# A four-layer graph network: edge tiles as they lie in place of edges sorted by the kernel

### What is the reference?

```python
src = src[argsort(dst)]; dst = dst[argsort(dst)]      # in setup_inputs
def reference(x, src, dst, edge_attr_32, edge_type_8, ...):
    h = relu(layernorm(x))                 # L0: messages with edge features
    msg = relu(h[src] + edge_attr @ We + be)
    h = h + segment_sum(msg, dst)
    x = x + relu(batchnorm(relu(h @ W1 + b1) @ W2 + b2))
    h = relu(layernorm(x))                 # L1: two graph convolutions
    ...                                    # each: segment_sum((h @ W)[src] * dinv[src] * dinv[dst], dst)
    h = relu(layernorm(x))                 # L2: two layers with 8 relations
    for l in range(2):                     # transformed: 8 tables, one for each edge type
        agg = segment_sum(transformed[etype, src] * edge_norm, dst)
        h = agg + h @ loop_w[l] + bias[l]  # relu between the layers
    x = x + h
    h = relu(layernorm(x))                 # L3: ten steps with the same edges, from dst to src
    for _ in range(10):
        out = segment_sum(out[dst] * w, src) * 0.9 + h * 0.1
    return x + out / theta
```

### What was edited?

The sort, the scatter and the records in DRAM are gone. A tile is 128 consecutive edges of the input (782 tiles), and since the edges are expected in order of target, a path of at most 830 pairs of a tile and a target block (padded to 832) covers them: one step of the path goes to the next tile or to the next block. Edge features are read in place, and `edge_attr @ We` is made in the stage of the sums, slot by slot of eight tiles. Each pair has one code matrix for all source blocks: seven source groups share one number of 24 bits, as digits of three bits, and ScalarE takes the digits apart once for each target block (49 times). The sums by target of L0 go into the same PSUM cell as the counts. The gathers of L0 and L2 go over 782 tiles, with a ring of 72 tiles in place of 32, and the sums go over 832 pairs. A flag (the sum of all counts is not 100,000, or a number is over 24 bits) is read when the fast path has ended; where it is set, a general path computes everything again from the input. The program of L0 and of all gathers is unrolled.

```diff
+TL = EC + 1
+CHUNKS = -(-TL // P)
+TP = CHUNKS * P
+BEYOND = 2.0 * NB * P
...
-T = 832
-assert T >= E // P + NB and T % (2 * GT * SLOTS) == 0
...
+GS = -(-TL // GT)
+PAIRS = 832
+PS = PAIRS // GT
+assert TL + NB - 1 <= PAIRS and PAIRS % (4 * GT) == 0
+ROUNDS = PS // 4
+FULL_ROUNDS = GS // 4
+RING = 72
+AHEAD = 2 * GT
+assert RING >= NB - 1 + GT + AHEAD and RING % GT == 0 and GS > 4 * FULL_ROUNDS
...
-            def scatter_dst(slot, number):
-                pool.wait_ge(staged, number)
-                begin()
-                for c in range(MC):
-                    pool.indirect_dma_start(out=rec_dst, out_offset=at(ap=stage_pos[:, slot, c:c + 1], axis=0),
-                                            in_=stage[:, slot, c, :], in_offset=None).then_inc(scattered[slot], 16)
...
+            def gather_all(n, source, index):
+                for G in range(GS):
+                    need = PAIRS * n + max(0, G * GT - AHEAD)
+                    if need:
+                        pool.wait_ge(pairs_done, need)
+                    for t in range(G * GT, G * GT + tiles_of(G)):
+                        pool.indirect_dma_start(out=row_at[:, t % RING, 0:D], out_offset=None, in_=source,
+                                                in_offset=at(ap=index[:, t:t + 1], axis=0)).then_inc(gathered[G % 4], 16)
...
+            pool.wait_ge(rows_kept, 2)
+            pool.wait_ge(pairs_known, 1)
+            pool.wait_ge(table_out, 16)
+            gather_all(0, table, row_src)
+            for l in range(2):
+                relations_written(l)
+                gather_all(1 + l, table_rel, row_rel)
...
-            def keep_cells(row, parity):
-                ends = limits_of(act, cell_ends, row * SG, SG, 1, PAIRS + PAIR_RING)
-                for g in range(SG):
-                    q = row * SG + g
-                    at = 2 * ((parity + g) % IN_FLIGHT)
-                    cell = cell_sums[:, at:at + 2, 0:HALF]
-                    act.wait_ge(pairs_done, ends[g])
-                    act.wait_ge(cell_out[g], row * 16 + 16)
-                    act.sem_inc(begun, 1)
-                    nc.scalar.copy(cell_st[g].rearrange("p (b n) -> p b n", n=HALF), cell,
-                                   saturate=False).then_inc(cell_kept, 1)
-                    nc.scalar.activation(cell, cell, ACT.Relu, bias=minus[:, 0:1],
-                                         accum_out=over[:, bass.ds(q, 1)]).then_inc(cells_free, 1)
-                    act.wait_ge(cell_kept, q + 1)
-                    act.dma_start(counts_T[g, :, bass.ds(row * GC, GC)], cell_st[g].bitcast(U8)).then_inc(cell_out[g], 16)
...
+            def keep_block(b, end):
+                cell = psum[:, b % IN_FLIGHT * CELL:b % IN_FLIGHT * CELL + GC]
+                sums_of = psum[:, b % IN_FLIGHT * CELL + GC:b % IN_FLIGHT * CELL + GC + RS]
+                st = cell_st[b % 2]
+
+                def lift(shift, to):
+                    nc.scalar.activation(lifted[to], cell, ACT.Copy, scale=float(2 ** shift)).then_inc(lifts, 1)
+
+                def digits(number, of, byte, n, to, top=False):
+                    act.wait_ge(lifts, 4 * b + number)
+                    given = lifted_bytes[of][:, :, byte:byte + n].rearrange("p n k -> p k n")
+                    if top:
+                        return nc.scalar.copy(st[:, to:to + n, :], given)
+                    return nc.scalar.activation(st[:, to:to + 2 * n - 1:2, :], given, ACT.Identity, bias=byte_mid[:, 0:1],
+                                                scale=1.0 / 32)
+                act.wait_ge(pairs_done, end)
+                if b >= 2:
+                    act.wait_ge(cell_out[b % 2], 16 * (b // 2))
+                nc.scalar.copy(acc_and_n[:, b * RS:(b + 1) * RS], sums_of)
+                lift(5, 0)
+                lift(2, 1)
+                lift(6, 2)
+                digits(1, 0, 0, 2, 0).then_inc(first_digits, 1)
+                digits(2, 1, 0, 2, 1)
+                act.wait_ge(first_digits, b + 1)
+                lift(3, 0)
+                digits(3, 2, 2, 1, 4)
+                nc.scalar.copy(sums_of, no_row[:, 0:RS])
+                nc.scalar.activation(cell, cell, ACT.Relu, bias=minus_most[:, 0:1],
+                                     accum_out=over[:, b:b + 1]).then_inc(cells_free, 1)
+                digits(4, 0, 2, 1, 5)
+                digits(4, 0, 3, 1, 6, top=True).then_inc(cell_kept, 1)
+                act.wait_ge(cell_kept, b + 1)
+                act.dma_start(counts_T[:, :, b * GC:(b + 1) * GC].rearrange("g p n -> p g n"), st).then_inc(cell_out[b % 2], 16)
...
+            def edge_transposes(G, g, arrived):
+                n = tiles_of(G) if isinstance(G, int) else GT
+                pe.wait_ge(ea_arrived[g], arrived)
+                for i in range(2):
+                    m = min(4, n - 4 * i) * ED
+                    last = nc.tensor.transpose(edge_T[0:m, i, :], ea_in[:, g, 4 * i * ED:4 * i * ED + m], ident[:, :])
                 last.then_inc(ea_read, 1)
 
-            def edge_product_end(n, used):
-                pe.wait_ge(ea_kept, n + 1)
-                if used is not None:
-                    pe.wait_ge(ea_used, used)
-                for k in range(3):
-                    m = min(4, MC - 4 * k)
-                    last = nc.tensor.matmul(edge_out[k][:, 0:m * D], eaT[0:m * ED, k * P:(k + 1) * P],
...
+            def edge_product(G, number):
+                n = tiles_of(G) if isinstance(G, int) else GT
+                pe.wait_ge(ea_kept, number)
+                for i in range(2):
+                    m = min(4, n - 4 * i)
+                    last = nc.tensor.matmul(edge_out[:, i, 0:m * D], eaT[0:m * ED, i * P:(i + 1) * P],
                                             we_diag[0:m * ED, 0:m * D], start=True, stop=True)
                 last.then_inc(ea_out, 1)
...
+            def pair_slot(G, g, arrived=None):
+                v = values_of(pe, pe_numbers, G * NUM, NUM, 0, (1 << 24) - 1)
+                at = [nc.s_assert_within(v[k] & (4 * BANK * 2 - 1), 0, (IN_FLIGHT - 1) * CELL, skip_runtime_bounds_check_because=known)
+                      for k in range(GT)]
+                row = [nc.s_assert_within(v[GT + k], 0, (RING - 1) * RS, skip_runtime_bounds_check_because=known)
+                       for k in range(GT)]
+                free = [nc.s_assert_within(v[2 * GT + k] & 63, 1, NB, skip_runtime_bounds_check_because=known)
+                        for k in range(len(WAITS))]
+                looped = not isinstance(G, int)
+                if looped or G < GS:
+                    pe.wait_ge(msg_ready, G + 1)
+                if looped or G + 1 < GS:
+                    edge_product(G + 1, G + 2)
+                if looped or G + 2 < GS:
+                    edge_transposes(G + 2, (g + 2) % 4, arrived)
+                pe.wait_ge(onehot_ready, G + 1)
                 pe.sem_inc(begun, 1)
-                for i in range(2):
-                    nc.tensor.matmul(message_sums[:, 4 * i:4 * i + 4, :], no_row[:, :],
-                                     col_no[:, 0:4 * RS].rearrange("p (i w) -> p i w", i=4), start=True, stop=True)
-                pe.wait_ge(onehot_ready, G + 1)
-                pe.wait_ge(msg_ready, G + 1)
-                for j in range(GT):
-                    nc.tensor.matmul(message_bank[:, bass.ds(at[j], RS)], onehot[:, g % 2, j * P:(j + 1) * P], rows[:, g, j, :],
-                                     start=False, stop=True, skip_group_check=True).then_inc(rows_free, 1)
-
-            def pair_sums(k0, q, at):
-                for k in range(PER_SLOT):
-                    i = k % PAIR_RING
+                for k in range(GT):
+                    i = (g % 2) * GT + k
+                    if k in (0, 3, 6):
+                        pe.wait_ge(cells_free, free[k // 3])
+                        pe.sem_inc(begun, 1)
                     if k % 2 == 0:
-                        pe.wait_ge(pair_ready, k0 + k + 2)
-                        pe.wait_ge(cells_free, q[k // 2])
+                        pe.wait_ge(pair_ready, G * GT + (k + 2))
                         pe.sem_inc(begun, 1)
-                    for j in range(2):
-                        last = nc.tensor.matmul(psum[:, bass.ds(at[k] + j * BANK, HALF)], place_oh[i],
-                                                code_oh[i][:, j * HALF:(j + 1) * HALF], start=False, stop=True,
-                                                skip_group_check=True)
-                    last.then_inc(pairs_done, 1)
-
-            with pe.Fori(0, LAG) as it:
-                for g in range(SLOTS):
-                    sum_messages(g, it * SLOTS + g, targets_of(it * SLOTS + g, False)[2])
-            at_round = 0
-            for rounds, _ in PHASES:
-                with pe.Fori(0, rounds) as it:
-                    for g in range(SLOTS):
-                        G = (it + (LAG + at_round)) * SLOTS + g
-                        at, q, tiles_at = targets_of(G, True)
```

(179 more changed lines are left out.)

2431 lines of the change are left out of this document (894 added, 1537 removed).

### What does the profiler show before the change?

One profiled execution on the slowest core, in us unless ns is written; L12 is line 12 of the kernel. 1 busy time (PEld: TensorE's weight loads), 2 busy tenths in 40 slices (PEclk: granted clock), 3 DMA queues, 4 the chain that ended last, 5 costly groups with the idle time before them and its releaser, 6 DMA issues.

```text
span 7406.4 us, 135699 instructions
## 1 busy us (share of the span) xinstructions
PE 5256.3 (71%) x44143; PEld 4328.7 (58%) x44180; DVE 2415.6 (33%) x4635; ACT 1581.7 (21%) x3471; POOL 3318.4 (45%) x3299
## 2 busy tenths in 40 slices
PE   4444434777766789755555665656389999999998
PEld 3222212444333579544444454444389999999998
DVE  6110016999877521422222222222231111111112
ACT  3322220246676200311111211111000000000000
POOL 3777777777766000177777377777600000000000
PEclk8666665889888899866666766566599999999999
DMA  8222217334435236333333633333356666666665
GB/s 295 64 66 63 60 58 79 85 102 111 110 104 96 100 117 208 119 82 74 82 74 82 131 81 82 74 82 76 42 192 199 199 199 198 198 199 199 199 197 159
DMA packets 532597, 914.46 MB, mean 123 GB/s; under 512 B 223705, under 2 KB 366058, under 8 KB 532254
## 3 DMA queue, kind: packets, MB, share of 16 engines
q1 hardware_dynamic: 285816, 621.27, 27.3%
q0 software_dynamic: 104896, 162.89, 11.3%
q10 hardware_dynamic: 141670, 128.06, 5.6%
HBM read 705.38 MB, written 205.67 MB: 123 GB/s over the span
## 4 chain that ended last, share of the span: by engine, by line
PE 42%; POOL 28%; issue 14%; DVE 7%; DMA 3%; DVEq 3%; SPq 1%; ACT 1%; ACTq 1%; POOLq 0%
PE bank L1479 32%; POOL rows L791 18%; POOL rec_dst L776 10%; PE bank L1324 3%; DMA rows<-relation_table,staged_rows 3%; PE bank L1418 2%; PE bank L1456 2%; DVEq L1924 1%; SPq L587 1%; PE bank L1313 1%; DVE rows L1893 1%; DVE own_term L1926 1%; DVE staged_records L1926 1%; DVE onehot L1883 1%; PE bank L1413 1%
## 5 line engine op out<-in xcount | busy, mean ns | idle before, releaser
L791 POOL DMA_INDIRECT rows<-relation_table,staged_rows x1664 | 1623.6, 976 | 1315.1 <-DMA staged_rows<-table_rows_of_tiles 808.6
L1479 PE MATMUL bank<-own_term,h_transposed 128*128 128x192 f16 x16464 | 1378.9, 247 | 56.1 <-DMA h_transposed<-edge_counts_T 33.4
L1479 PEld LDWEIGHTS bank<-own_term,h_transposed 128*128 128x128 fp8e4 x16464 | 1365.1, 98 | 57.8 <-issue 56.6
L791 POOL DMA_INDIRECT rows<-node_table,records_in x832 | 891.1, 1071 | 351.6 <-issue 239.1
L1479 PE MATMUL bank<-own_term,staged_records 128*128 128x192 f16 x12348 | 1032.4, 246 | 0.0
L1479 PEld LDWEIGHTS bank<-own_term,staged_records 128*128 128x128 fp8e4 x12348 | 1020.0, 98 | 0.0
L776 POOL DMA_INDIRECT rec_dst<-staged_records,staged_record_rows x781 | 785.7, 1006 | 241.2 <-issue 241.2
L1413 PE MATMUL bank<-column_numbers,no_row 128*128 128x384 f16 x416 | 158.7, 481 | 892.3 <-DMA rows<-relation_table,staged_rows 529.0
L2004 DVE TENSOR_TENSOR edge_sums<-edge_sums,bank 128x768 f32 x208 | 198.5, 954 | 1723.0 <-PE bank L1418 1723.0
L1418 PEld LDWEIGHTS bank<-rows,onehot 128*128 128x128 f32 x3328 | 686.1, 311 | 58.9 <-issue 58.8
L1418 PE MATMUL bank<-rows,onehot 128*128 128x96 f32 x3328 | 693.9, 397 | 0.0
(11 more groups left out here) (351 smaller groups left out, 5488.2 us busy)
## 6 DMA issues: line engine op xcount, KB each, us to landing
h_transposed<-edge_counts SPq DMA_DIRECT2D x280, 784.0 KB, 4.2
staged_records<-edge_counts SPq DMA_DIRECT2D x210, 784.0 KB, 4.2
h_transposed<-edge_counts_T SPq DMA_DIRECT2D x56, 784.0 KB, 4.3
rec_dst<-records_in SPq DMA_DIRECT2D x80, 520.0 KB, 7.1
records_in<-rec_dst SPq DMA_DIRECT2D x104, 400.0 KB
edge_counts_T<-staged_records ACTq DMA_DIRECT2D x343, 112.0 KB
staged_records<-edge_counts_T ACTq DMA_DIRECT2D x49, 784.0 KB, 5.4
edge_counts<-staged_records ACTq DMA_DIRECT2D x49, 784.0 KB, 7.2
```

The lines of the kernel that those rows point to most:

```text
L791: pool.indirect_dma_start(out=rows[:, g, j, 0:D], out_offset=None, in_=source, in_offset=at(ap=index(g, j), axis=0)).then_inc(gathered[g], 16)
L1479: last = nc.tensor.matmul(banks[j][:, 0:2 * D], slots[c][:, at:at + P], z[:, c * SB + i, :], start=(c == 0 and i == 0), stop=(c == SG - 1 ...
```

### How long did it take before?

| what | value |
| --- | --- |
| median time of 3 runs | 7410.28 us (7407.77 to 7413.47) |
| span of the profiled execution | 7406.4 us |
| busy: TensorE matmul / weight load | 5256.3 / 4328.7 us |
| busy: VectorE / ScalarE / GpSimd | 2415.6 / 1581.7 / 3318.4 us |
| granted TensorE clock, mean | 0.805 |
| 0 to 1,150 us: sort and scatter | GpSimd 799.8 us busy, VectorE 253.6 us |
| 1,500 to 2,000 us: sums of L0 and counts | VectorE 462.2, GpSimd 375.1, TensorE 374.3 us busy, clock 0.89 |
| 2,450 to 2,950 us: dense layer of L0, convolutions of L1 | TensorE 426.7 us busy |
| 3,200 to 4,100 us: first gather pass of L2 | GpSimd 686.1, TensorE 516.6 us busy |
| 5,400 to 7,406 us: ten dense steps of L3 | TensorE 1980.2 us busy |

### Faster or slower?

New time over old: 0.8362, so faster.

The kernel after takes 6,195.13 us (median of 4 runs, 6,192.14 to 6,205.81), the kernel before 7,409.76 us: a ratio of 0.8362, with a 95% interval of 0.835 to 0.8374. The flag was not set, so the general path did not run. The profiled execution has a span of 6,190.1 us and a mean granted TensorE clock of 0.842 (before: 0.805).

A forecast was written before the change was run, and what follows sets the result against it. Sort and scatter held the first stage and VectorE paced the second, where afterwards VectorE, TensorE and GpSimd would be nearly level. Sum: 7,410 - 1,060 - 70 (second stage) - 110 (L2) = 6,170 us, between 5,980 and 6,420.

The forecast's parts named there:

- the new preparation: Before the first gather: loads, norm, table write and some forty operations on 832 columns, estimated at 100 us.
- this term: Before the first gather: 1,160.6 us of sort and scatter give way to an estimated 100, so about 1,060 us go.
- the one for L2: L2's gathers: 50 fewer in each of two passes at about 1.3 us save 130 us, some 20 given back.
- The second stage: From first to last gather of L0: three engines nearly level wait on each other; 1,190 us in place of 1,260.
- TensorE's whole slot: Second stage, a slot of eight pairs: 6.9 us of TensorE, plus edge products estimated at 3 us.
- The expected waiting: Second stage: VectorE, TensorE and GpSimd, nearly level, wait on each other; stage taken as 1,190 us.
- a possible brake on the last blocks: Second stage's end: ScalarE's taking apart of digits may hold up the last, thin blocks; no size given.
- a longer tail: L2: the longer tail of pairs gives back some 20 of the 130 us saved by fewer gathers.

### Why was the prediction right?

The prediction was 6,170 us, in a range of 5,980 to 6,420; measured were 6,195.13 us.

**The cause of the gain.** The kernel became 1,216 us shorter in the profiled executions because the edges are no longer sorted and scattered before the first gather, and their features no longer multiplied there: the first gather of L0 starts at 71.8 us in place of 1,160.6, and that is 1,089 us of it. The prediction put 1,060 us there, from the start of the first gather before and an estimate of 100 us for the new preparation, which took 28 us less. That the sum came within 25 us is in part luck: this term was 29 us too small, and the one for L2, below, 52 us too large.

**What in the sort cost the time.** The prediction named the sort and the scatter together. In the kernel before, the scatter's instructions are 69.0% of the chain of waits between 100 and 1,160 us. Without the writes of the scatter (all tiles then empty, each gather reading 128 fixed rows) that kernel started its first gather at 725.2 us and was 401 us shorter (ratio 0.9459). So the scatter was the slowest chain of the first stage: to take it away alone would have brought a third of the gain. What stood second, with 725 us, was mostly not the finding of places: in that run about half of the chain is the products of the edge features and their copies, and about a quarter the finding of places. This is read from the chain; a run without either of them was not made. The change moves these products into the second stage, where they took 3.1 us of TensorE a slot.

**The second stage.** The prediction expected VectorE, TensorE and GpSimd to be nearly level, to wait on each other, and to need 1,190 us; the stage took 1,208.6. Most of its parts were right as well: VectorE 9.4 us a slot of eight pairs (measured are 955 us of these operations for 104 slots, 9.2 us), edge products and transposes 3 us a slot on TensorE (3.1). TensorE's whole slot was put too high, 9.9 us with those products; it was busy 853.2 us, 8.2 us a slot. The expected waiting is there: VectorE stands 343 us, because the copy of the next slot's edge features comes first in its slot, and TensorE makes them only when it has the last clamped rows of VectorE. With this copy moved behind the pair matrices, the stage took 1,141 us, 67 us less, and the program a ratio of 0.8226 in place of 0.8362; there GpSimd's 782 gathers fill 1,041 us, with 25.5 us of waiting for TensorE left.

**Why this stage did not grow, although it took over the edge products.** It makes matrices for 832 pairs in place of 1,152. With VectorE's matrices of three of eight pairs made twice, 1,144 in all, the stage took 1,402.9 us, more than the 1,273.6 before the change. So the smaller number of VectorE's matrices, which comes from packing the groups of sources, is worth up to 194 us here, which the difference of 65 us between the two kernels hides; 37 of the 194 us are slower edge products of TensorE in that run. What TensorE's smaller number of products and ScalarE's taking apart of digits add or take was not tested.

**ScalarE** was named as a possible brake on the last blocks, without a price. Behind the last gather the stage still needs 100.9 us, and there ScalarE is the busiest engine. The busy time in those stretches, in the kernel after, with the copy moved, and with the matrices made twice (stretch, its length, busy us of TensorE, its weight loads, VectorE, ScalarE, GpSimd; then clock, DMA share, GB/s):

```profile
1180.00:1280.00 100.00, 58.86 (x292) 43.59 (x290) 49.89 (x143) 86.42 (x106) 0.41 (x1) 0.79 0.20 66
```

```profile
1114.00:1213.00 99.00, 54.83 (x280) 41.13 (x283) 42.71 (x124) 85.46 (x104) 0.09 (x1) 0.81 0.21 66
```

```profile
1371.00:1475.00 104.00, 58.33 (x291) 43.11 (x294) 66.23 (x192) 86.42 (x106) 0.45 (x1) 0.78 0.20 63
```

ScalarE is busy some 86 us in each, and 18.1 us more work on VectorE lengthened the stretch by only 3.8 us. So VectorE does not set this tail; that ScalarE's digits do is likely, and no run tested it. At its end VectorE waits 28.4 us, for TensorE's last products and then for ScalarE's last digits.

**L2: the mis-sized term.** The prediction put 110 us there, 130 from 100 fewer gathers, less 20 for a longer tail; measured are 58.4 us. Two sizes were wrong. The gathers saved 107 us in the two passes, not 130: in the first pass their starts run from 1,942.6 to 2,953.4 us, 1,010.8 us in place of 1,064.0, since one gather took 1.294 us there in place of 1.280. And the tail cost 49 us, not 20: from the last gather's start to the next layer's first transposes TensorE needed 59.4 us in place of 32.1 in the first pass, 27 us more, and to the first step of L3 82.5 us in place of 60.9 in the second, 22 us more. The last gather of the first pass and those transposes, after the change and then before it:

```profile
2953.43 0.94 POOL L580 DMA_INDIRECT rows<-relation_table,relation_rows_of_tiles  x1 [0.30 <-issue]
...
3012.88 1.08 PE L1010 MATMUL bank<-ident,h 128*96 128x128 f32 x8 [0.34 <-DVEq L1465]
```

```profile
4163.68 0.94 POOL L791 DMA_INDIRECT rows<-relation_table,staged_rows  x1 [0.30 <-issue]
...
4195.76 1.08 PE L1445 MATMUL bank<-ident,h 128*96 128x128 f32 x8 [0.36 <-DVEq L2117]
```

A slot of pairs waits for the gather group of its own number, while its tiles lie up to six groups earlier near the end of the path; so the last slots run through after all gathers have been started: seven slots of sums start behind the last gather's start, before the change two. This is read from the program and the trace; a run with earlier waits was not made.

**On the gathers' pace.** GpSimd needs a median of 944 ns for one gather of 128 rows and mostly 0.30 us to the next, in both kernels. The Trainium skill says (DMA: Bandwidth & Descriptors, section on SWDGE vs HWDGE vs iDMA) that GpSimd writes descriptors into SBUF state from which VectorE locks it out in some of its modes. The means agree with it in direction, with the same medians. In the second stage, before and after the change (busy us, mean ns):

```profile
L791 POOL DMA_INDIRECT rows<-node_table,records_in x832 | 891.1, 1071 | 351.6 <-issue 239.1 <-PE bank L1313 99.7 <-DMA records_in<-rec_dst 12.8
```

```profile
L580 POOL DMA_INDIRECT rows<-node_table,table_rows_of_tiles x782 | 790.4, 1011 | 385.9 <-issue 223.7 <-PE bank L901 94.5 <-DMA node_table<-edge_sums 67.8
```

Before the change a gather took 1,071 ns there, with VectorE 1,057.5 us busy of 1,238, and 976 ns in L2, with VectorE 224.0 us busy of 1,092; after it 1,011 ns, with VectorE 755.9 us busy of 1,109, and 989 ns in L2, with VectorE 217.7 us busy of 1,040. But with VectorE's matrices of three of eight pairs made twice, and VectorE 945.3 us busy of 1,299, it stayed at 1,010 ns. Other work differs between these stages too, so that VectorE is the cause is not shown.

### What carries over to other kernels?

Before a sort is made faster, ask whether the order of the input already gives what the sort is for, with a flag and a slow path for the rest; and see which chain stands second before counting the slowest one's whole time as gain (here the scatter alone was worth 401 us of 1,089, because other work before the first gather still needed 725 us). Where two engines hand work to each other in every slot, put the operation that needs the other engine's newest result last in the slot, behind work that needs nothing. When loops are padded, price the slots that run after the last transfer: fewer transfers bring less than their number says.

### What did the runs show of the hardware?

Gathers that read one DRAM row 128 times were very slow to land in the one run that had them, although GpSimd issues them at the same pace (944 ns in the median): the packets of its queue took 0.787 us each (47.0% of 16 engines over 8,359.4 us for 79,872 packets), against 0.100 us (7.1% over 7,049.6 us) when a gather read 128 different rows. A packet here is about 1.5 KB, four rows (122.84 MB in 79,872 packets). An experiment that empties an index table changes this cost too.
